# Attention probabilities and the high f16 parts of the weights moved from VectorE to ScalarE

### Which function is being tuned?

```python
q  = _ln(_fp8_linear_pertensor(ln_out, wq, wq_scale, q_in_scale), qln_w, qln_b)     # the same for k, v and qx
kx, vx = jnp.split(jnp.einsum('bsi,oi->bso', cond, w_kv_x), 2, axis=-1)             # kx is normalised too
scores = jnp.einsum('bsghd,btgd->bghst', q, k) * scale
p = jax.nn.softmax(scores, axis=-1)
core = jnp.einsum('bghst,btgd->bsghd', p, v)                                        # the same with qx, kx, vx
cat = jnp.concatenate([core, xout], axis=-1)
return jnp.einsum('bsi,oi->bso', _div_clamp_fp8(cat, proj_smooth), wproj) * (proj_in_scale * proj_w_scale)
```

### What was edited?

ScalarE gets two new steps in each unit: `probabilities`, which multiplies the exponentials by the reciprocals after its second round of transposed tiles and ahead of its items of slot 3, and, where r is 0, 1 or 2, `high_weights` at the end of the unit. VectorE keeps only the reciprocals (`row_scales`). Its low parts now wait for the high parts that ScalarE made in the same unit, and stand behind the statistics. The block maxima of unit r = 4 stand behind the reciprocals instead of ahead of them.

```diff
@@ -604,6 +605,22 @@
                                        scale=expscale[:, 1:2], accum_out=rsum[:, b, 0:1])
                 i.then_inc(s_free, 1)
                 act.drain().then_inc(exp_done, 1)
+
+            def probabilities(U):
+
+                u, b = U % UNITS, U % 2
+                act.wait_ge(rinv_ready, U + 1)
+                for v in range(4 if u == 0 else 1):
+                    part = xp[:, b, v * S:v * S + S] if u == 0 else xp[:, b, 0:T]
+                    i = copy(part, part, rinv[:, b, v:v + 1])
+                act.drain().then_inc(p_ready, 1)
+
+            def high_weights(p, piece):
+
+                act.wait_ge(w_scaled, p)
+                for src, scale, hi, lo in weight_parts(p % 2, p)[piece::3]:
+                    copy(hi, src, scale)
+                act.drain().then_inc(w_hi, 1)
 
             def take_turned(U, which):
                 u = U % UNITS
@@ -719,8 +736,12 @@
                     item(n, g, 2)
                 if 0 < U < STEPS:
                     take_turned(U - 1, 1)
+                if U < STEPS:
+                    probabilities(U)
                 for n, g in items_at(U, 3):
                     item(n, g, 3)
+                if r < 3 and G < NG:
+                    high_weights(G + 2, r)
                 if G == NG - 1 and r == 1:
 
                     act.wait_ge(syn_in, 16 * 2)
@@ -1178,13 +1199,13 @@
                     ts(proj_scale[:, p - 2:p - 1], out_scale[:], winv[:, 2:3], ALU.mult)
                 dve.drain()
 
-            def split_weights(p, piece=None, hi_by_scalar=False):
+            def split_weights(p, piece=None, hi_made=None):
 
                 parts = weight_parts(p % 2, p)
                 if piece is not None:
                     parts = parts[piece::3]
-                if hi_by_scalar:
-                    dve.wait_ge(w_hi, 1)
+                if hi_made is not None:
+                    dve.wait_ge(w_hi, hi_made)
                 else:
                     for src, scale, hi, lo in parts:
                         ts(hi, src, scale, ALU.mult)
@@ -1218,17 +1239,12 @@
                 dve.drain()
                 ts(nmx[:, b, 0:n], mx[:, b, 0:n], expscale[:, c:c + 1], ALU.mult).then_inc(max_ready, 1)
 
-            def probabilities(U):
-
-                u, b = U % UNITS, U % 2
-                n = 4 if u == 0 else 1
+            def row_scales(U):
+
+                b, n = U % 2, 4 if U % UNITS == 0 else 1
                 dve.wait_ge(exp_done, U + 1)
                 dve.reciprocal(rinv[:, b, 0:n], rsum[:, b, 0:n])
-                dve.drain()
-                for v in range(n):
-                    part = xp[:, b, v * S:v * S + S] if u == 0 else xp[:, b, 0:T]
-                    i = ts(part, part, rinv[:, b, v:v + 1], ALU.mult)
-                i.then_inc(p_ready, 1)
+                dve.drain().then_inc(rinv_ready, 1)
 
             def take_turned(U, which):
                 u = U % UNITS
@@ -1366,7 +1382,7 @@
             dve.wait_ge(mask_in, 32)
             linear_values(0)
             linear_values(1)
-            split_weights(0, hi_by_scalar=True)
+            split_weights(0, hi_made=1)
             linear_values(2)
             key_scales()
             for t in range(3, TT):
@@ -1405,22 +1421,21 @@
                 quantise(U, 0)
                 if r == 0 and G < NG:
                     package_scales(G + 2, G + 5)
+                    dve.sem_inc(w_scaled, 1)
+                if U == 2:
+
+                    statistics(0)
+                if U < STEPS:
+                    row_scales(U)
                 if r == 4 and G + 3 < PACKAGES:
                     block_maxima(G + 3, G + 6)
                     across()
-                if r == 0 and G < NG:
-                    split_weights(G + 2, 0)
-                if U == 2:
-
-                    statistics(0)
-                if U < STEPS:
-                    probabilities(U)
                 if turns:
                     take_turned(U - 1, 1)
-                if 1 <= r < 3 and G < NG:
-                    split_weights(G + 2, r)
                 if 1 <= r <= 3 and more and U != 1:
                     statistics(r - 1)
+                if r < 3 and G < NG:
+                    split_weights(G + 2, r, hi_made=3 * G + r + 2)
                 quantise(U, 1)
                 if r == 4 and 1 <= G < NG - 1:
                     accumulate(G - 1)
```

More of the change, by code:

```diff
@@ L270, in build @@
         max_ready, exp_done, p_ready = sem("max_ready"), sem("exp_done"), sem("p_ready")
+        rinv_ready = sem("rinv_ready")
         fq_in, fq_ready, cat_ready = sem("fq_in"), sem("fq_ready"), sem("cat_ready")
```

### What does the profiler show before the change?

One profiled execution on the slowest core, in us unless ns is written; L12 is line 12 of the kernel. 1 busy time (PEld: TensorE's weight loads), 2 busy tenths in 40 slices (PEclk: granted clock), 3 DMA queues, 4 the chain that ended last, 5 costly groups with the idle time before them and its releaser, 6 DMA issues.

```text
span 693.1 us, 10446 instructions; the slowest of 8 cores (683.0 to 693.1 us)
## 1 busy us (share of the span) xinstructions
PE 559.9 (81%) x3314; PEld 406.4 (59%) x3314; DVE 531.7 (77%) x1326; ACT 355.5 (51%) x676; POOL 311.9 (45%) x371
## 2 busy tenths in 40 slices
PE   0869998987798898889789888898988887876525
PEld 0336776565675676667567666676775675622222
DVE  4883766689989988988998998886695927379655
ACT  1543343364755655755665574674676374435520
POOL 2050232427536716734844752673672725334450
PEclk9968999698999999999999999999999989899968
DMA  7001020002002002000200200100253000000000
GB/s 205 14 0 62 1 92 1 1 1 91 1 1 91 1 1 92 2 1 12 80 1 1 92 0 1 32 1 1 70 183 121 1 1 0 1 0 1 0 0 16
DMA packets 5750, 22.14 MB, mean 32 GB/s; under 512 B 1216, under 2 KB 2368, under 8 KB 4288
## 3 DMA queue, kind: packets, MB, share of 16 engines
q1 hardware_dynamic: 5312, 21.41, 9.1%
q10 hardware_dynamic: 384, 0.07, 0.1%
HBM read 21.21 MB, written 0.26 MB: 31 GB/s over the span
## 4 chain that ended last, share of the span: by engine, by line
DVE 32%; PE 18%; issue 18%; DVEq 12%; POOLq 9%; ACT 4%; POOL 3%; DMA 2%; ACTq 1%; SPq 0%
DVE xp L1098 5%; PE pM L777 4%; DVEq L1218 4%; PE pS L971 3%; PE pS L777 3%; PE pT L956 3%; PE pO L777 3%; ACT xp L603 3%; DVE w16m L1193 2%; DVE fm L1098 2%; DVE wblk L1148 2%; DMA stage<-w_small 2%; DVE bnst_k L1204 2%; DVEq L1191 2%; DVE mx L1217 1%
## 5 line engine op out<-in xcount | busy, mean ns | idle before, releaser
L777 PE MATMUL pO<-pT_cross,v 128*128 128x256 f32 (+3 forms) x442 | 101.5, 385 | 0.0
L777 PEld LDWEIGHTS pO<-pT_cross,v 128*128 128x128 f32 (+1 forms) x442 | 82.8, 203 | 10.1
L869 PE MATMUL pT<-ident,xp 128*128 128x128 f32 (+1 forms) x480 | 70.2, 288 | 22.0 <-DVE xp L1098 20.8
L777 PE MATMUL pS<-kx,qk 128*128 128x512 f16 (+1 forms) x384 | 78.7, 359 | 6.4 <-POOL kx L426 5.2
L559 ACT ACTIVATE nat<-pM,gsp 128x256 f32<-128x256 f32 x82 | 36.3, 462 | 91.2 <-PE pM L777 89.2
L603 ACT ACTIVATE xp<-pS,nmx,expscale 128x1601 f32<-128x1601 f32 x32 | 54.0, 1688 | 42.9 <-DVE nmx L1098 42.3
L869 PEld LDWEIGHTS pT<-ident,xp 128*128 128x128 f32 (+1 forms) x480 | 58.1, 148 | 27.5 <-DVE xp L1098 23.4
L777 PEld LDWEIGHTS pS<-kx,qk 128*128 128x128 f16 x384 | 37.6, 105 | 49.0 <-issue 11.5
L1217 DVE TENSOR_REDUCE mx<-pS 128x1 f32<-128x1601 f32 x32 | 58.1, 1815 | 8.1 <-PE pS L777 8.0
L913 PE MATMUL pS<-bd_sb,ident 128*128 128x512 f32 x88 | 46.9, 660 | 19.9 <-DVEq L1516 11.7
L777 PE MATMUL pM<-w16m,ctx_space 128*128 128x256 f16 (+1 forms) x456 | 56.8, 273 | 0.5
(11 more groups left out here) (251 smaller groups left out, 1231.0 us busy)
## 6 DMA issues: line engine op xcount, KB each, us to landing
wraw<-wg SPq DMA_DIRECT2D x8, 1024.0 KB, 5.9
wraw<-wp SPq DMA_DIRECT2D x8, 512.0 KB, 6.9
nat<-factors SPq DMA_DIRECT2D x1, 2048.0 KB, 8.1
nat<-ctx_t SPq DMA_DIRECT2D x2, 800.5 KB, 9.6
w16m<-wsyn SPq DMA_DIRECT2D x1, 1024.0 KB, 6.2
w16m<-wout SPq DMA_DIRECT2D x1, 1024.0 KB, 9.1
stage<-w_small SPq DMA_DIRECT2D x1, 512.0 KB, 14.4
wraw<-w_small SPq DMA_DIRECT2D x2, 256.0 KB, 9.7
```

Source lines behind the costliest of these rows:

```text
L777: i = pe.matmul(o, a, b, start=first and n == 0, stop=last and n == len(pairs) - 1, skip_group_check=lax)
L869: i = pe.transpose(pT[c % 2][0:m, (t - lo) * P:(t - lo) * P + P], xp[:, b, at:at + m], ident[:])
```

### How long did it take before?

| what | value |
|---|---|
| time, median of 3 runs | 693.31 us (692.35 to 697.99) |
| profiled execution, its own time | 695.07 us |
| its span on the slowest core | 693.1 us |
| busy, TensorE / VectorE / ScalarE / GpSimd | 559.9 / 531.7 / 355.5 / 311.9 us (81 / 77 / 51 / 45%) |
| 300 to 360 us, the same four engines | 51.3 / 53.9 / 34.7 / 30.1 us of 60 |
| chain that ended last | VectorE 32% and its queue 12%, TensorE 18%, issue 18%, ScalarE 4% |
| the same unit (r = 3) of two groups in a row, start of `xp<-xp,rinv` | 335.63 and 391.66 us |
| 330 to 387.4 us, VectorE: `xp<-xp,rinv` of 1,601 / of 256 columns | 5.4 / 1.1 us |
| 330 to 387.4 us, VectorE: high parts of 128 / 256 / 512 / 1,024 columns | 3.1 / 1.3 / 0.5 / 0.7 us |
| ScalarE, mean of one: `stage` to `kx` of 128 / 512 columns, `xp` to `pT_cross` of 1,024 | 309 / 630 / 1,148 ns |

### What happened to the run time?

Run time went up by 10.1%.

The changed kernel takes 765.9 us (median of 4 runs, 762.41 to 767.63) against 693.24 us for the kernel before, measured beside it: 1.101 times as long, with a 95% interval of 1.094 to 1.109, or about 73 us more. The kernel before was measured again beside the experiments, at 695.24 and 695.03 us. Medians and spreads take in all timed runs, while the ratios leave out those runs in which the cores of one die showed a lower granted clock and took longer.

A forecast was written before the change was run, and what follows sets the result against it. The prediction took VectorE to bound the main loop, at 56.0 us a group. Longer waits for ScalarE's high parts added 3.7 us a group, 22 us over six groups, taken as 19 for overlaps: 712 us, between 690 and 726.

The forecast's parts named there:

- The way: Whole kernel: slower by over 1% at a chance of 0.68, within 1% 0.15, faster by over 1% 0.17.
- the first mechanism: Units 0 to 2: VectorE's low parts wait for ScalarE's late high parts, delaying the next maxima; 3.5 us in unit 0.
- The bound before: Main loop: VectorE bounds it, 53.9 of 60 us busy; a group takes 56.0 us, the change removes some 12.
- Room on ScalarE: Each group: ScalarE gets 13.4 us of copies and high parts and would be busy some 46 us of 56.
- Unit 0, 3.5 us longer by the chain through ScalarE: Unit r = 0: next maxima start near 365.9 instead of 362.4, behind ScalarE's high parts and VectorE's low parts.
- The chain's terms: Unit 0: output 0.5, turned tiles 0.8, probabilities 1.9, item 0 0.84, high parts 2.3, low parts 2.3, rounding 0.8 us.
- Units 1 and 2, 0.8 and 0.3 us longer: Same chain: about 0.8 us more in unit 1; in unit 2 11.3 us from exponentials to maxima, against 11.0.
- Units 3 and 4: Unit 3 gains 0.9 us, up to TensorE's scores; unit 4 gains nothing, its block maxima waiting 1.3 us for exponentials.
- The sum: Main loop: 3.7 us a group longer, 22 us over six full groups, less in the last two; 19 taken for overlaps.
- The rival: Main loop: low parts find high parts ready, 3 us a group saved, 670 us; faster by over 1% given 0.17.

### Why was the prediction wrong?

The prediction gave 712 us, slower by 19, and the measured time is 766 us, slower by 73. The way and the first mechanism were right; the size was not. The main cause of the outcome has two halves. VectorE's low f16 parts of the weights wait for high parts that ScalarE makes last in the unit, and with the next row maxima standing behind them this wait lengthens units 0 to 2 of the five in a group (about 34 us of the 73, most of it in unit 0). And the wait pushes the low parts of units 1 and 2 into GpSimd's passes over the rows that are being normalised, which hold them up (about 37 us); GpSimd stood in no term of the prediction. With GpSimd released only behind the low parts, nothing else changed, the kernel took 729.3 us; with the low parts made one unit later, where neither the wait nor the collision occurs, 688.4 us, under the 693 to 695 us of the kernel before.

- **The bound before.** That VectorE bounded the main loop was right. With the probabilities alone on ScalarE and the weights split behind the reciprocals on VectorE, the kernel took 674.7 us, 0.970 times the kernel before. A group fell from 56.2 to 53.0 us. The idea of the change had a gain in it; how much of it is the probabilities and how much the order (reciprocals ahead of the split, block maxima behind them) no run separates.
- **Room on ScalarE.** Right: by estimate it got 13.4 us a group, and the copies measured 1.63 us for 1,601 columns (estimated 1.7) and 0.50 for 256 (0.45), the high parts some 5.4 us a group (4.8). It is 58% busy afterwards, and the kernel of 688.4 us has the same load on ScalarE.
- **Unit 0, 3.5 us longer by the chain through ScalarE.** It was 3.0 us longer (10.7 to 13.7). The chain's terms, from the end of the exponentials at 356.2, add up to 9.4 us, which gives 365.6 and not 365.9, so 3.2 us longer; the measured value is nearer to that.
- **Units 1 and 2, 0.8 and 0.3 us longer.** This is the step that failed. They grew by 5.3 and 4.2 us. The chain itself was about right: with GpSimd released only behind the low parts, so without the collision, they were 1.4 and 0.6 us longer than before. But 0.8 and 0.3 us come out only if the low parts keep the lengths that they had in the kernel before, 1.1 and 1.5 us, where they stood ahead of the statistics; what GpSimd would be doing beside them was put at nothing, without a reason. The change puts them behind the statistics, which release GpSimd, and the wait for ScalarE lets GpSimd get as far as its long passes. In unit 1 the three low parts took 5.36 us instead of 1.14, two of them over 2.4 us each, both ending 0.3 us after a pass of GpSimd's; in unit 2 they took 4.7 us instead of 1.5. The collision is 7.5 of the 12.5 us by which a group grew (56.2 to 68.7).
- **Units 3 and 4.** Unit 3 was to gain 0.9 us and gained 0.1; unit 4 was to gain nothing and did not.
- **The sum.** 3.7 us a group over six groups, cut to 19 us in all. Without the collision a group took 61.2 us instead of 56.2, and the kernel about 34 us more than before, so even this term was sized too small, by 15 us: 5.0 us a group and not 3.7, chiefly because unit 3's 0.9 us did not come and unit 1 was 0.6 us longer, on top of the 3 us taken off for overlaps, and the later groups grew too.
- **The rival.** It had the low parts find their high parts ready and the time come down to 670 us. The change itself has no such place; once the low parts are given one, a unit later, the time is 688.4 us.

The trace of the kernel before held signs of the collision. In unit 2 of its first group the low parts themselves met the passes, and took 5.5 us where the next five groups have 1.5:

```profile
153.35 2.45 POOL L417 TENSOR_TENSOR nat<-nat,mv_q 128x1280 f32<-128x1280 f32 x1
153.69 2.66 DVE L1193 SCALAR_TENSOR_TENSOR w16m<-wraw,comb,w16m 128x128 f16<-128x128 f32 x2
155.94 2.59 POOL L419 TENSOR_TENSOR nat<-nat,rstd_n 128x1280 f32<-128x1280 f32 x1
156.27 2.81 DVE L1193 SCALAR_TENSOR_TENSOR w16m<-wraw,rec,w16m 128x512 f16<-128x512 f32 x1
```

And from 330 to 387.4 us its busy rows gave 3.1 us for four high parts of 128 columns, 0.8 us each, where those of 256 columns took 0.35, and one of the four ran for 2.34 us beside a pass of GpSimd's that took 2.89. A mean that grows as the tile shrinks was a cost of the neighbour, not of the instruction. The low parts of 2.3 to 2.8 us gave the price that the prediction lacked.

The page "SBUF — State Buffer" of the Trainium skill, section "Who interferes with whom", says that VectorE and GpSimd share a pair of ports, and that a VectorE instruction with two inputs in SBUF contends with a GpSimd instruction that reads SBUF, the loser being blocked until the other is done. The low part reads `wraw` and the high part, two tensors in SBUF, and its 2.63 us beside a pass of 2.33, ending 0.3 us after it, agree with a full block. The same section names `tensor_scalar` among those that can take the pair in a two-port mode, and the roundings of 1.66 and 1.96 us instead of 0.2 are of that operation.

### What carries over to other kernels?

Work moved to an idle engine is paid where its result is awaited: ask what stands behind the waiting instruction in its own program (here the row maxima that feed everything), and give the consumer a place a stage later before moving the producer. Where VectorE and GpSimd both work on SBUF, check what each step would run beside after the move; a wait of 2 us can turn a 1 us step into a 5 us one, and cores of one run that differ by 4% without a matching clock are a sign of it. Hand over first what other engines wait for: with the probabilities on ScalarE, the same split of the weights in unit 0 behind the reciprocals instead of ahead of them took the kernel from 722.4 to 674.7 us, and from 686.7 to 662.2 us on a core whose clock was high in both.

### What did the runs show of the hardware?

- In the changed kernel a low part of 256 columns took 2.63 us beside a GpSimd pass of 2.33 us and 0.48 us without one, while the pass itself had the same 2.33 us in both cases. The record has VectorE's instruction start 0.01 us ahead of GpSimd's, and VectorE was still the one held up; who wins is not to be read from such starts.
- Whether they collide hung on about a microsecond: core 7's low parts of a unit 1, for which VectorE had waited 1.39 us, were ending when the pass began; core 3's, after a wait of 2.34 us, were starting. Cores of that run took 733.0 to 765.7 us, and 27 of these 33 us lie between the first and the last row maxima of the main loop.
- With the high parts back on VectorE, ahead of the reciprocals, TensorE stood idle for 4.50 us; in the next 3.6 us the granted clock was 0.50, and eight products took 1.89 us instead of 1.04. Why four cores of that kernel had a mean clock of 0.82 to 0.83 (0.80 from 200 to 500 us on core 0, with TensorE busy over 90 of each 100 us) while two had 0.94 stays open; no run here separates it.
